# Attention scores from fp32 projections in four row groups, in place of placed bf16 parts

## What was changed

The copies of q and k out of PSUM now go straight to fp32 tiles `qs[g]` and `ks[g]` of 128 x 861, in which head h of the group lies on partitions 32h to 32h + 31. A score is one fp32 matmul (in two column pieces) of the 32 rows of its head. The bf16 parts, the remainders, the transfers and their semaphores are gone. The tiles that the parts shared with other work (the comparisons `less`, the feed-forward input `hz`) get memory of their own, and the waits on them change accordingly.

```diff
-        qparts = sb("qparts", [128, 3, NU], BF16)
-        kparts = sb("kparts", [128, 3, NU], BF16)
-        rest = {k: sb(f"rest_{k}", [128, NU]) for k in "qk"}
-        qs = [sb(f"qs{g}", [128, HQ, 2, NU], BF16) for g in range(2)]
-        ks = [sb(f"ks{g}", [128, HQ, 2, NU], BF16) for g in range(2)]
+        qs = [sb(f"qs{g}", [128, NU]) for g in range(2)]
+        ks = [sb(f"ks{g}", [128, NU]) for g in range(2)]
...
-        less = [(qparts, kparts)[t // 3][0:P, t % 3, :] for t in range(T - 1)] + [sb("less_last", [P, NU], BF16)[:, :]]
+        less_all = sb("less", [P, T, NU], BF16)
+        less = [less_all[:, t, :] for t in range(T)]
...
-        hz = [rest[k] for k in "qk"]
+        hz = [sb(f"hz{g}", [128, NU]) for g in range(2)]
...
-        def rests(eng, k, turn):
...
-            eng.wait_ge(top_ready, turn + 1)
-            eng.tensor_tensor(rest[k][:, :], rest[k][:, :], parts[:, 0, :], ALU.subtract).then_inc(rest_ready, 1)
...
-            def place_quad(g, turn):
...
-            def low_part(parts, k, mid_ready, parts_ready, turn):
...
-                pool.wait_ge(mid_ready, turn + 1)
-                pool.tensor_tensor(parts[:, 2, :], rest[k][:, :], parts[:, 1, :], ALU.subtract).then_inc(parts_ready, 1)
...
-            def evict_query_key(body, b, k, g, turn):
+            def evict_query_key(body, b, k, g):
 
                 j = Job(body, f"{k}{g}", b)
                 j.wait_filled(act)
-
-                wait_placed(act, turn)
-                if g == 0:
-
-                    wait(act, gelu_ready, 2 * b)
-                j.drain(copy(rest[k][:, :], j.tile[:, 0:NU]))
-
-            def top_part(body, b, k, g):
...
-            def mid_part(k, turn):
...
+                j.drain(copy({"q": qs, "k": ks}[k][g][:, :], j.tile[:, 0:NU]))
+
+            def query_key_done(body, b, g):
+
+                Job(body, f"k{g}", b).wait_drained(act)
+                act.sem_inc(qk_ready)
...
-                act.wait_ge((q_parts_ready, k_parts_ready)[g], turn)
+                wait(act, gelu_ready, START + turn)
                 j.drain(copy(hz[g][:, :], j.tile[:, 0:NU]))
...
             def scores(body, b, s, h):
                 g, t = s // T, s % T
-                if t == 0:
-                    pe.wait_ge(placed[h], PLACED * (2 * b + g + 1))
+                if t == 0 and h == 0:
+                    pe.wait_ge(qk_ready, 2 * b + g + 1)
                 j = job(body, f"s{s}.{h}", b)
-                for r in range(2):
-                    for a, z in pieces(NU):
-                        ins = pe.matmul(j.tile[0:P, a:z], qs[g][:, h, r, t * P:(t + 1) * P], ks[g][:, h, r, a:z],
-                                        start=(r == 0), stop=(r == 1))
+                top = DH * h
+                for a, z in pieces(NU):
+                    ins = pe.matmul(j.tile[0:P, a:z], qs[g][top:top + DH, t * P:(t + 1) * P],
+                                    ks[g][top:top + DH, a:z], start=True, stop=True)
                 j.fill(ins)
```

More of the change, by code:

```diff
@@ L52 @@
 STEPS = 2 * T
-PARTS = [((0, 0), (0, 2)), ((0, 1), (1, 2)), ((1, 0), (2, 0)), ((1, 1), (2, 1))]
 NEXT_JOBS = {(2, 0): ["A4"], (3, 1): ["A5"], (4, 3): ["A6"], (6, 0): ["A7"], (8, 0): ["A8"], (8, 2): ["A9"],
@@ L266, in build @@
         hub_ready = sem("hub_ready")
[L267 to L275, removed]
+        qk_ready = sem("qk_ready")
         negmax_ready = sem("negmax_ready")
@@ L300, in wait @@
                 eng.wait_ge(s, value)
[L302 to L307, removed]
         def settle(eng):
@@ L359, in restart @@
                     self.n = 0
-        def rests(eng, k, turn):
-            parts, top_ready, rest_ready = {"q": (qparts, q_top_ready, q_rest_ready),
-                                            "k": (kparts, k_top_ready, k_rest_ready)}[k]
-            eng.wait_ge(top_ready, turn + 1)
-            eng.tensor_tensor(rest[k][:, :], rest[k][:, :], parts[:, 0, :], ALU.subtract).then_inc(rest_ready, 1)
         def run(eng, iteration, prologue, epilogue):
@@ L487, in prologue @@
                         place_text(0)
-                        place_quad(0, 0)
             def iteration(body, b, nxt, prev):
-                place_quad(1, 2 * b + 1)
                 if nxt:
                     place_text(b + 1)
-                    place_quad(0, 2 * b + 2)
                     sp.wait_ge(patches_normed, b + 3)
@@ L517, in step @@
                 chain.sync()
-            for count in (base_ready, cand_ready, out_ready, stored, take_ready):
+            for count in (base_ready, cand_ready, gelu_ready, out_ready, stored, take_ready):
                 pool.sem_inc(count)
@@ L601, in make_hub @@
                                    bf_rep[0:P, :].unsqueeze(1).to_broadcast([P, T, D]), ALU.add).then_inc(hub_ready, 1)
-            def low_part(parts, k, mid_ready, parts_ready, turn):
-                pool.wait_ge(mid_ready, turn + 1)
-                pool.tensor_tensor(parts[:, 2, :], rest[k][:, :], parts[:, 1, :], ALU.subtract).then_inc(parts_ready, 1)
-            def low_parts(turn):
-                low_part(qparts, "q", q_mid_ready, q_parts_ready, turn)
-                low_part(kparts, "k", k_mid_ready, k_parts_ready, turn)
             def make_base(b):
@@ L658, in prologue @@
                 finish_norm("n", 0, n2, P, n_ready)
-                low_parts(0)
                 make_hub(0)
@@ L675, in iteration @@
                     sum_text(b + 1)
-                low_part(qparts, "q", q_mid_ready, q_parts_ready, 2 * b + 1)
-                low_part(kparts, "k", k_mid_ready, k_parts_ready, 2 * b + 1)
                 if nxt:
@@ L690, in iteration @@
                     make_hub(b + 1)
-                    low_part(qparts, "q", q_mid_ready, q_parts_ready, 2 * b + 2)
-                    rests(pool, "k", 2 * b + 2)
-                    low_part(kparts, "k", k_mid_ready, k_parts_ready, 2 * b + 2)
                     gather(b + 2, range(0, NS // 2))
@@ L815, in evict_embedded @@
                 act.sem_inc(embedded[name[1]])
-            def evict_query_key(body, b, k, g, turn):
+            def evict_query_key(body, b, k, g):
                 j = Job(body, f"{k}{g}", b)
                 j.wait_filled(act)
-                wait_placed(act, turn)
-                if g == 0:
-                    wait(act, gelu_ready, 2 * b)
-                j.drain(copy(rest[k][:, :], j.tile[:, 0:NU]))
-            def top_part(body, b, k, g):
-                Job(body, f"{k}{g}", b).wait_drained(act)
-                parts, ready = {"q": (qparts, q_top_ready), "k": (kparts, k_top_ready)}[k]
-                copy(parts[:, 0, :], rest[k][:, :]).then_inc(ready, 1)
-            def mid_part(k, turn):
[L836 to L839, removed]
+                j.drain(copy({"q": qs, "k": ks}[k][g][:, :], j.tile[:, 0:NU]))
+            def query_key_done(body, b, g):
+                Job(body, f"k{g}", b).wait_drained(act)
+                act.sem_inc(qk_ready)
             def evict_values(body, b, g):
@@ L903, in prologue @@
                 evict("prologue", "A9", 0, nT[0:D, :], D, P)
[L904 to L909, removed]
+                evict_query_key("prologue", 0, "q", 0)
+                evict_query_key("prologue", 0, "k", 0)
                 evict_values("prologue", 0, 0)
+                query_key_done("prologue", 0, 0)
                 evict_embedded("prologue", "A3", 0)
@@ L924, in iteration @@
                             if at == (4, 2):
-                                gelu_z(body, b, 0, 2 * b + 2)
+                                gelu_z(body, b, 0, 2 * b - 2)
                             if at == (5, 2):
-                                gelu_z(body, b, 1, 2 * b + 2)
+                                gelu_z(body, b, 1, 2 * b - 2)
                             if at == (7, 3):
@@ L934, in iteration @@
                         if at == (0, 2):
-                            evict_query_key(body, b, "q", 1, 2 * b + 1)
-                        if at == (0, 3):
-                            top_part(body, b, "q", 1)
+                            evict_query_key(body, b, "q", 1)
                         if at == (1, 0):
[L939 to L944, removed]
+                            evict_query_key(body, b, "k", 1)
+                        if at == (1, 1):
+                            query_key_done(body, b, 1)
                         if at == (6, 2):
@@ L965, in iteration @@
                             if at == (9, 0):
-                                evict_query_key(body, b, "q", 0, 2 * b + 2)
+                                evict_query_key(body, b, "q", 0)
                             if at == (9, 2):
-                                evict_query_key(body, b, "k", 0, 2 * b + 2)
-                                top_part(body, b, "q", 0)
-                                top_part(body, b, "k", 0)
+                                evict_query_key(body, b, "k", 0)
                             if at == (10, 0):
+                                query_key_done(body, b, 0)
```

(36 more changed lines are left out.)

## What the kernel has to compute

```python
qkv = normed @ W_qkv.T                      # 64 -> 3 * 256
q, k, v = to_heads(q), to_heads(k), to_heads(v)        # 8 heads, 32 wide
scores = jnp.einsum('bhid,bhjd->bhij', q, k) * D ** (-0.5)
attn = jax.nn.softmax(scores, axis=-1)
out = jnp.einsum('bhij,bhid->bhjd', attn, v) * gate
```

## The kernel as it stood

| | before |
|---|---|
| median of 3 runs | 1219.0 us (1216.17 to 1221.78) |
| span of the profiled execution | 1209.0 us |
| TensorE matmul / weight load | 925.8 us (77%) / 534.2 us (44%) |
| VectorE | 858.5 us (71%) |
| ScalarE | 719.5 us (60%) |
| GpSimd | 556.3 us (46%) |
| score matmuls (bf16, 1792) | 415.4 us busy, 361 ns mean |
| row maxima (448) | 467.2 us busy, 1048 ns mean |
| exponentials (448) | 437.0 us busy, 976 ns mean |
| placing of q and k | 256 + 256 transfers, 107.6 KB each |

### Profiler output for the unedited kernel

The page is one execution under the profiler, slowest core; times in us unless marked ns, Lnnn a source line. Parts: engine busy times, 40 slices in busy tenths (PEclk is TensorE's granted clock), DMA queues, the critical chain, the costliest instruction groups (busy, mean ns, idle before and its releaser), DMA issues.

```text
span 1209.0 us, 18605 instructions
## 1 busy us (share of the span) xinstructions
PE 925.8 (77%) x5720; PEld 534.2 (44%) x5720; DVE 858.5 (71%) x2094; ACT 719.5 (60%) x1308; POOL 556.3 (46%) x556
## 2 busy tenths in 40 slices
PE   1455798988779895888779895888779895988763
PEld 1333354544445453544445453544445453544332
DVE  5223887889569974889569974889559974877824
ACT  4143768666557675666557675576557675666510
POOL 2745723573168515673168514674068614250220
PEclk9857999999989998999989998999989998999955
DMA  2105413440143213330143212440143212430000
GB/s 38 33 6 137 99 29 84 95 91 1 45 99 93 53 29 80 89 90 0 44 106 80 58 29 71 97 90 0 44 98 87 59 25 72 96 89 1 14 8 21
DMA packets 73301, 71.92 MB, mean 59 GB/s; under 512 B 44075, under 2 KB 65048, under 8 KB 73240
## 3 DMA queue, kind: packets, MB, share of 16 engines
q1 hardware_dynamic: 68344, 68.23, 23.8%
q0 software_dynamic: 4896, 3.05, 1.7%
HBM read 9.65 MB, written 4.97 MB: 12 GB/s over the span
## 4 chain that ended last, share of the span: by engine, by line
PE 26%; DVE 21%; POOL 20%; issue 19%; SPq 6%; ACT 4%; DMA 2%; DVEq 1%; POOLq 0%; ACTq 0%
DVE negmax L1074 12%; PE slot L1542 9%; POOL rows_flat L552 7%; SPq L397 6%; PE o_acc L1555 5%; PE slot L1439 4%; PE slot L1432 3%; ACT e_flat L858 3%; POOL rows_flat L563 2%; POOL qparts L606 2%; DVE qparts L1143 2%; PE slot L1426 2%; PE slot L1590 2%; DMA ks<-kparts 1%; DVE s_txt L1086 1%
## 5 line engine op out<-in xcount | busy, mean ns | idle before, releaser
L1074 DVE TENSOR_REDUCE negmax<-slot 123x1 f32<-123x861 f32 x448 | 467.2, 1048 | 204.6 <-PE slot L1542 185.9
L858 ACT ACTIVATE e_flat<-slot,negmax 123x861 f32<-123x861 f32 x448 | 437.0, 976 | 289.0 <-DVE negmax L1074 286.2
L1542 PE MATMUL slot<-ks,qs 128*123 128x512 bf16 (+1 forms) x1792 | 415.4, 361 | 141.2 <-ACT e_flat L858 125.2
L1542 PEld LDWEIGHTS slot<-ks,qs 128*123 128x123 bf16 x1792 | 224.1, 139 | 325.2 <-ACT e_flat L858 196.6
L1555 PE MATMUL o_acc<-e_flat,vs 123*32 123x349 f32 (+1 forms) x1792 | 188.8, 538 | 5.5 <-DVE vs L1102 4.8
L552 POOL DMA_INDIRECT rows_flat<-in_L_txt_tables,ids_now x153 | 158.3, 1035 | 62.7 <-issue 62.7
L631 POOL PARTITION_ALL_REDUCE edge<-edge x8 | 3.0, 377 | 225.3 <-issue 225.3
L1555 PEld LDWEIGHTS o_acc<-e_flat,vs 123*32 123x32 f32 x1792 | 47.7, 110 | 109.6 <-issue 97.0
L858 ACT ACTIVATION_READ_ACCUMULATOR e_flat<-slot,negmax 123x1 f32 x448 | 87.1, 194 | 0.0
L715 ACT ACTIVATE kparts<-rest_k 128x861 bf16<-128x861 f32 x32 | 29.4, 920 | 70.9 <-POOL rest_k L366 68.7
L1432 PE MATMUL slot<-nT,wqkv 96*128 96x349 f32 (+1 forms) x128 | 56.5, 568 | 16.4 <-ACT e_flat L858 15.4
(11 more groups left out here) (217 smaller groups left out, 1382.7 us busy)
## 6 DMA issues: line engine op xcount, KB each, us to landing
qs<-qparts SPq DMA_DIRECT2D x256, 107.6 KB
ks<-kparts SPq DMA_DIRECT2D x256, 107.6 KB
patches<-in_x SPq DMA_DIRECT2D x120, 49.0 KB
out<-o_c SPq DMA_DIRECT2D x16, 196.0 KB
rows_flat<-in_L_txt_tables,ids_now POOLq DMA_INDIRECT x153
out<-o_c SPq DMA_DIRECT2D x8, 215.2 KB
e_flat<-in_L_attn_W_qkv SPq DMA_DIRECT2D x1, 192.0 KB
h_all<-text SPq DMA_DIRECT2D x8, 19.2 KB
```

The costliest lines, as they stand in the source:

```text
L858: j.drain(act.activation(e[:, s % 2, h, :, :], j.tile[0:P, 0:NU].rearrange("p (t q) -> p t q", t=T), ACT.Exp, bias=negmax[:, s % 2, h:h + ...
L1074: dve.tensor_reduce(out=negmax[:, s % 2, h:h + 1], in_=j.tile[0:P, 0:NU], axis=AX.X, op=ALU.max, negate=True).then_inc(negmax_ready, 1)
L1542: ins = pe.matmul(j.tile[0:P, a:z], qs[g][:, h, r, t * P:(t + 1) * P], ks[g][:, h, r, a:z], start=(r == 0), stop=(r == 1))
```

## A guess before measuring

The prediction took TensorE as nearly the limit where the change acts. It summed 1219 - 80 (waits) - 15 (copies) + 115 (longer scores) = 1239 us, range 1165 to 1330, with slower at 0.55.

## Measured

The kernel now needs 43.4% more time.

The changed kernel took 1746.0 us (median of 4 runs, 1738.4 to 1752.0) against 1217.6 us before (median of 4 runs): 1.434 times as long, 95% interval 1.428 to 1.439. The mean granted clock of TensorE was 0.926 in the profile before and is 0.669 now; 1.0 is the upper of its two levels, 2.4 GHz, and 0.5 the lower, 1.2 GHz.

The account below looks back on a forecast made before the run.

Parts of the forecast that it names:

- waits and copies removed: Transfers, remainders, low parts and their copies go: about 80 us for waits on the path, another 15 for copies and subtractions.
- Overlap of the row groups: Heads in different row groups should run side by side on TensorE, if neighbours in the queue with free slots.
- the longer scores: 448 fp32 scores on TensorE, 1.61 us against 0.95 each: about 115 us added, between 56 and 195.
- the forecast's best case of 1180 us: Row groups overlap like column groups, slots mostly free, only 56 us paid: about 1180 us; chance of faster overall 0.37.
- Longer scores without overlap: Each of 448 scores on TensorE takes 0.66 us more, at most 296 us in all.
- The removed waits: Two waits on the path, ScalarE's for k's remainder and the first scores' for placed parts, go: together about 80 us.
- ScalarE's waits for the remainder of k: ScalarE waits six times for GpSimd's remainder of k, 68.7 us in all, everything behind it standing still; this goes.
- the wait for the first placed parts: The first scores wait up to 11.3 us for the placed parts; this goes.
- the saved copies: Copies and subtractions taken from ScalarE, VectorE and GpSimd, mostly off the path, given 15 us.

## Review

### Why the prediction was wrong

The forecast was slower, 1239 us, in a range of 1165 to 1330; the kernel took 1746. The direction held, the size did not.

**The main cause is the granted clock.** Score matmuls that take in only 32 rows of the array brought TensorE's mean clock from 0.926 (before) to 0.669, and everything on that engine got slower with it. The same number of fp32 matmuls on all 128 rows (a kernel for timing, in which a score is the sum of four heads) can't overlap at all and yet took 1302.6 us, at a clock of 0.971. With 64 rows it was 1467.6 us at 0.847, and with 32 rows but a single row group 2123.4 us at 0.590:

| scores | time, us | mean clock | TensorE busy: scores | other work |
|---|---|---|---|---|
| before: bf16, 128 rows, 2 x 861 columns | 1217.6 | 0.926 | 415.4 | 510.4 |
| fp32, 128 rows | 1302.6 | 0.971 | 718.4 | 477.2 |
| fp32, 128 rows, zeros on 96 of k | 1336.3 | 0.969 | 726.7 | 493.1 |
| fp32, 64 rows, two row groups | 1467.6 | 0.847 | 763.0 | 581.4 |
| **the change: fp32, 32 rows, four row groups** | **1746.0** | **0.669** | **825.4** | **772.6** |
| bf16, 32 rows, four times | 1924.7 | 0.599 | 984.5 | 832.5 |
| fp32, 32 rows, one row group | 2123.4 | 0.590 | 1185.8 | 848.0 |

The last column is TensorE's busy time less that of the scores. It holds the same matmuls in every row and is larger the lower the clock is, but for small steps among the first three rows. Between 128 and 32 rows the profiled span grew by 451 us (1298.4 to 1749.9): 295 us is this other work, 107 the scores themselves (half the clock, partly made up by overlap), and 49 more idle time. These three are measured in the two profiles and add up.

The same can be set against the kernel before. Busy time times granted clock, summed over windows of 1 us, gives what TensorE's work would take at full clock; it is an estimate from the traces. For the scores it gives 403.5 us before, 716.6 for fp32 on 128 rows, 543.0 in the change and 698.5 with a single row group. For the other work it gives 481.7, 462.6, 497.0 and 488.7: nearly the same in all four, so what made it longer was the clock. The time lost to the lower clock is TensorE's busy time less these two: 41 us before and 558 in the change. The profiled span grew by 541 us (1209.0 to 1749.9), and this is where it went, beside what the forecast put there:

| part | forecast, us | found, us |
|---|---|---|
| scores on TensorE, at full clock | +115 | +140 |
| other work on TensorE, at full clock | 0 | +15 |
| waits and copies removed; found: idle time of TensorE | -95 | -131 |
| time lost to the lower clock | 0 | +517 |

**The step that failed** is one that the sum made without saying it: every duration was read where the clock stood at 1.0 (an fp32 product 1.61 us, the attention product 1.66 us, from 545 to 560 us of the kernel before) and carried over as if the changed kernel would have the same clock. So the clock's term was put at nothing, without a reason, and it came to 517 us. In the changed kernel a projection of the same 861 columns and the attention product take 3.2 and 3.1 us in the stretches at 0.50. All ways in which the time could end otherwise were about overlap; none was about the clock, so the range was far too narrow at its upper end.

The Trainium skill, on the page "TensorE: Matmul & The Clock Gate", section "What's actually happening", says that the clock is set by how busy the engine has been recently. The changed kernel's trace doesn't agree, if busy is read as the profile's busy time: from 740 to 760 us TensorE was busy 20.00 of 20 us at a clock of 0.50. The two would agree if the rows that a matmul takes in were part of being busy; these runs point that way, and how the chip counts none of them shows.

**Overlap of the row groups: right.** The forecast took from the attention product's four column groups that heads in different row groups would run side by side. They do: two heads end in 3.24 us where one takes 3.23, both at half clock, and three in 1.73 us where one takes 1.70, both at full clock. Where the slot of the second head comes free late, the pair takes longer, 2.38 us at full clock. The forecast set 115 us for the longer scores, between 56 us (all neighbours overlap) and 195 (each run of scores ends later); counted at full clock they cost 140. So this term was about right, and the forecast's best case of 1180 us, in which every run had to cost a single product, did not come in full even apart from the clock. The same page of the Trainium skill, section "Measured speedup vs the span model", gives 3.07 times for four tiles of 32 rows and 512 columns; here two heads side by side give 1.99 times (2 x 3.23 / 3.24) and three 2.95 times (3 x 1.70 / 1.73), and four can't be in flight with three slots. What the whole kernel would take with this overlap at a steady full clock no run shows.

**Longer scores without overlap: the price was right, what could take it up was undersized.** The forecast said at most 296 us more for 448 products that overlap nowhere. With 128 rows, where none can, the scores took 303 us more of TensorE (718.4 against 415.4). The time rose by only 85 us all the same, since TensorE's idle time fell from 283 to 103 us and its other work from 510 to 477, at a higher mean clock: 303 - 180 - 33 = 90, against 89 between the two profiled spans.

**The removed waits: gone, and worth something only where TensorE isn't full.** ScalarE's waits for the remainder of k (68.7 us) and the wait for the first placed parts (11.3 us) no longer occur. The forecast gave them 80 us and the saved copies 15. TensorE's idle time fell by 131 us in the changed kernel and by 180 us with 128 rows; how much of that is these waits, and how much the longer scores filling gaps, was not measured. In the changed kernel TensorE is the limit nearly everywhere (busy 91% of the span), and the copies and subtractions saved on the other engines bring nothing: VectorE's own row maxima wait 781 us for it.

### What to carry to other kernels

Before matmuls of all 128 rows are cut into 32-row matmuls, count what TensorE's other work would cost at half the clock: here the work that the change didn't touch went from 510 to 773 us of TensorE. If a contraction is short and its neighbours in the queue can't fill the array, padding it with rows of zeros can be the better way: it took 1336 us against 1746 for the same computation. Neither beat the 1218 us of the kernel before, whose bf16 scores kept TensorE for 415 us where fp32 scores of 128 rows keep it for 718. When TensorE is near its limit, look at the granted clock of a changed kernel first, and at one unchanged matmul beside it.

### What the runs showed of the hardware that was not expected

- TensorE with matmuls in flight all the time (10.00 of 10 us) can stand at a granted clock of 0.50. The mean clock went with the rows per score matmul: 0.669, 0.847 and 0.971 for 32, 64 and 128 rows.
- Rows of zeros in the streamed operand held the clock up like rows of data: 0.969 against 0.971.
- The clock is low with either type: 0.599 with four bf16 passes of 32 rows per score, 0.669 with one fp32 product of 32 rows. What makes the difference between these two was not looked into.
- 32-row fp32 matmuls of two or three heads end together when their slots are free (3.24 us for two against 3.23 for one at half clock, 1.73 for three against 1.70 for one at full clock). With four accumulating bf16 passes per head, two heads took 4.62 us against 3.13 for one, at half clock.
